# Tile 0 of the first block worked by pairs of 128-token blocks, with its result kept as rows of tokens

**Profile.** How to read it: one execution, slowest core, us unless ns; L and a number is a source line. 1 busy time by engine, 2 the same in 40 slices (tenths; PEclk the granted TensorE clock), 3 DMA queues, 4 the chain that set the end, 5 groups by cost and what they waited for, 6 DMA issues and landing times.

```text
span 388.5 us, 6173 instructions; the slowest of 8 cores (381.7 to 388.5 us)
## 1 busy us (share of the span) xinstructions
PE 349.3 (90%) x2356; PEld 247.1 (64%) x2356; DVE 230.7 (59%) x504; ACT 205.4 (53%) x365; POOL 122.8 (32%) x150
## 2 busy tenths in 40 slices
PE   7686988999999998989987799999888998999995
PEld 7445465767587777855444366889533443699994
DVE  1469187876578676278986555373589860243321
ACT  2362824665655555534546564556306687745452
POOL 4232732200001044746232136436300000165653
PEclk9999999999999999999999789999789999999999
DMA  7998000000050000810000000009100000000000
GB/s 140 311 284 248 0 2 1 0 2 0 1 72 2 0 0 22 198 25 4 1 4 1 2 0 1 2 2 219 26 1 3 2 5 3 3 0 15 2 2 14
DMA packets 14345, 15.68 MB, mean 40 GB/s; under 512 B 1542, under 2 KB 11318, under 8 KB 14070
## 3 DMA queue, kind: packets, MB, share of 16 engines
q1 hardware_dynamic: 13884, 14.82, 14.8%
q10 hardware_dynamic: 432, 0.47, 0.6%
HBM read 12.61 MB, written 2.67 MB: 39 GB/s over the span
## 4 chain that ended last, share of the span: by engine, by line
PE 46%; DVE 17%; ACT 9%; issue 5%; DMA 4%; POOL 3%; SPq 2%; POOLq 0%; DVEq 0%; ACTq 0%
PE ps L810 7%; PE ps L812 7%; PE ps L811 7%; PE ps L851 4%; PE ps L929 3%; DMA q_all<-qd 3%; DVE negp L1537 3%; PE ps L853 3%; PE ps L852 3%; DVE hid L1471 3%; PE ps L1018 3%; ACT h_hi L1206 3%; PE ps L986 2%; DVE ps L1531 2%; PE ps L699 2%
## 5 line engine op out<-in xcount | busy, mean ns | idle before, releaser
L686 POOL TENSOR_TENSOR h_lo<-hid,h_hi 128x512 fp32r<-128x512 f32 x62 | 79.6, 1287 | 126.3 <-ACT h_hi L1206 126.3
L1200 ACT ACTIVATE sg<-ps 128x512 f32<-128x512 f32 x88 | 52.6, 598 | 82.3 <-PE ps L812 82.2
L810 PE MATMUL ps<-xn_hi,w_hi 128*128 128x512 f32 (+1 forms) x256 | 93.2, 364 | 1.8 <-DVE hid L1471 1.3
L1471 DVE TENSOR_TENSOR hid<-sg,ps 128x512 f32<-128x512 f32 x88 | 59.9, 682 | 50.7 <-PE ps L812 48.2
L811 PE MATMUL ps<-xn_lo,w_hi 128*128 128x512 f32 (+1 forms) x256 | 87.0, 340 | 0.0
L812 PE MATMUL ps<-xn_hi,w_lo 128*128 128x512 f32 (+1 forms) x256 | 86.9, 339 | 0.0
L1206 ACT CAST h_hi<-hid 128x512 fp32r<-128x512 f32 x96 | 58.9, 614 | 12.3 <-DVE hid L1471 12.2
L810 PEld LDWEIGHTS ps<-xn_hi,w_hi 128*128 128x128 f32 x256 | 48.6, 190 | 16.2 <-issue 6.9
L812 PEld LDWEIGHTS ps<-xn_hi,w_lo 128*128 128x128 f32 x256 | 48.7, 190 | 5.6
L811 PEld LDWEIGHTS ps<-xn_lo,w_hi 128*128 128x128 f32 x256 | 48.7, 190 | 5.2 <-issue 1.2
L851 PE MATMUL ps<-h_hi,w_hi 128*128 128x512 f32 (+1 forms) x128 | 46.9, 367 | 4.6 <-POOL h_lo L686 3.4
(11 more groups left out here) (168 smaller groups left out, 427.7 us busy)
## 6 DMA issues: line engine op xcount, KB each, us to landing
w_raw<-in_Wg SPq DMA_DIRECT2D x4, 512.0 KB, 10.4
w_raw<-in_Wu SPq DMA_DIRECT2D x4, 512.0 KB, 8.9
w_raw<-in_Wd SPq DMA_DIRECT2D x4, 512.0 KB, 10.9
k_all<-kd SPq DMA_DIRECT2D x4, 256.0 KB, 4.3
kd<-k_part SPq DMA_DIRECT2D x2, 384.0 KB, 2.8
q_all<-qd SPq DMA_DIRECT2D x4, 192.0 KB, 6.0
x<-in_hidden SPq DMA_DIRECT2D x2, 256.0 KB, 5.9
rinv<-in_rinv SPq DMA_DIRECT2D x1, 512.0 KB, 11.0
```

The costliest lines, as they stand in the source:

```text
L686: g.tensor_tensor(h_lo[:, k % H_BUFS, :], hid[:, k % 4, :], h_hi[:, k % H_BUFS, :].bitcast(F32), ALU.subtract).then_inc(f["hlo_pool"], 1)
L810: pe.matmul(dst[:, at], w_hi[m][:, w], x_hi[:, tok], start=True, stop=False)
L1200: a.activation(sg[:, k % 2, :], gate_bank(k), ACT.Silu).then_inc(f["gated"], 1)
L1471: v.tensor_tensor(hid[:, k % 4, :], sg[:, k % 2, :], up_bank(k), ALU.mult).then_inc(f["prod"], 1)
```

**Old kernel.**

- time, median of 3 runs: 397.9 us (392.89 to 399.9)
- profiled execution, its own time: 390.31 us
- its span, the slowest of 8 cores: 388.5 us (381.7 to 388.5)
- busy: PE, PEld, DVE, ACT, POOL: 90%, 64%, 59%, 53%, 32%
- granted clock, in 40 slices: tenths 9 or more in 38, 7 in two (slices 25 and 29)
- low part of the hidden tile, POOL (62) and DVE (34): 1287 and 723 ns each
- chain that ended last, by engine: PE 46%, DVE 17%, ACT 9%, issue 5%, DMA 4%, POOL 3%

**Task.**

```python
x = x + hybrid(layernorm(x))          # the first block
x = x + ffn(layernorm(x))             # 8 experts: silu(x Wg) * (x Wu) Wd, summed
x = x + attention(layernorm(x))       # 16 heads of 8
x = x + ffn(layernorm(x))

def hybrid(x):
    x = x + conv(ln(x))               # grouped causal convolution, 4 taps
    h = ln(x); q, k, v = h Wq + bq, h Wk + bk, h Wv + bv
    pooled_q = cumsum(q) / (1, 2, 3, ...)
    pooled_k = cumsum(pooled_q * k) / (1, 2, 3, ...)
    x = x + pooled_k * v
    return x + (gelu(ln(x) Wb + bb) Wu + bu)
```

**Modification.** Tile 0's transposes are spread over two banks each, two blocks to a bank, and signalled by pairs. The combined root of the input norm is taken first and by itself, and VectorE scales both versions of the tile (`both`, `tok`). `h2` and `h3` are made half by ScalarE, half by VectorE. T9 adds its two summands in PSUM; a second pair of banks collects x, the block's sum (`a2`, now with the bias) and the down product with tokens on the partitions, in place of y, T13 and x1 of tile 0. Also: an Identity activation loads ScalarE's table first; two loads (`rinv`, boom weights) are issued later; fewer `keep_warm` products; T7 of tile 1 comes between up products, norm9 of tile 0 before the second tile's statistics; one low part of the weights on GpSimd comes earlier; the attention's result (`o_out`) is copied one place later, and VectorE makes the last step's low part. The core of the diff:

```diff
-VECTOR_LOW = tuple(range(CH)) + (FIRST_STEP[TILES] + 2, FIRST_STEP[TILES] + 3)
+VECTOR_LOW = tuple(range(CH)) + (FIRST_STEP[TILES] + 2, FIRST_STEP[TILES] + 3, STEPS - 1)
...
+TOKEN_BANKS, FEATURE_BANKS, SUM_BANKS, UP_BANKS, FIRST_V_BANK = (0, 2), (4, 7), (3, 1), (0, 2), 4
+PAIR = SUB // 2
...
-        done = first + per - 1 + later[-1]
+        done = first + per - 1 + VALUES_LATER
...
-WARM_FIRST = (20, 5, 8, 13, 8, 4)
+WARM_FIRST = (14, 2, 6, 2, 8, 4)
...
+        def token_block(banks, j):
+            return bank(banks[j // PAIR])[:, j * P:(j + 1) * P]
...
-            sp.dma_start(rinv[:], ap["rinv"].to_broadcast([P, S])).then_inc(s["rinv_loaded"], 16)
-            sp.dma_start(W(T_BOOM, T_CONV - T_BOOM), ap["first"][:, T_BOOM * P:T_CONV * P]).then_inc(s["boom_loaded"], 16)
...
+                    if (r, m) == (0, 1):
+                        sp.dma_start(rinv[:], ap["rinv"].to_broadcast([P, S])).then_inc(s["rinv_loaded"], 16)
+                    if (r, m) == (1, 0):
+                        sp.dma_start(W(T_BOOM, T_CONV - T_BOOM), ap["first"][:, T_BOOM * P:T_CONV * P]
+                                     ).then_inc(s["boom_loaded"], 16)
...
+                if lo == 0:
+                    link(g.tensor_tensor(lnx[:, L_BOTH, lo:hi], tmpx[:, 1, lo:hi], half[:, lo:hi], ALU.pow))
+                    link(g.tensor_tensor(lnx[:, L_RSTD, lo:hi], tmpx[:, 0, lo:hi], half[:, lo:hi], ALU.pow))
+                    return
...
             pool.wait_ge(s["a_n5"], SUB)
             low_part(0, 0)
             inner_norm(2, "a_mv9", 0, False)
+            pool.wait_ge(s["a_n9"], SUB)
+            low_part(0, 1)
             inner_norm(4, "a_mv5", 1, False)
-            pool.wait_ge(s["a_n9"], SUB)
             pool.wait_ge(s["a_n5"], BLK)
-            low_part(0, 1)
             low_part(0, 2)
             low_part(1, 0)
             roots(f, 0, SUB, SUB, mv, lnw)
...
+            def transposed_pair(b, banks, src, one_more=None):
+                for j in range(SUB):
+                    if banks[j // PAIR] == b:
+                        if one_more is not None:
+                            pe.wait_ge(one_more, j + 1)
+                        mm = pe.transpose(token_block(banks, j), src[:, j * P:(j + 1) * P], ident[:])
+                return mm
+            def added_pair(b, banks, src, stop):
+                for j in range(SUB):
+                    if banks[j // PAIR] == b:
+                        mm = pe.matmul(token_block(banks, j), src[:, j * P:(j + 1) * P], ident[:],
+                                       start=False, stop=stop and j % PAIR == PAIR - 1)
+                return mm
+            def added_pairs(banks, src):
+                for b in banks:
+                    mm = added_pair(b, banks, src, False)
+                return mm
...
+                if name == "T1h":
+                    for j in range(SUB):
+                        if u == 0:
+                            pe.wait_ge(s["a_tokh"], j + 1)
+                        elif j == 0:
+                            pe.wait_ge(s["a_toka"], SUB)
+                        at = slice(u * NT + j * P, u * NT + (j + 1) * P)
+                        mm = pe.transpose(bank((1, 6)[u])[:, j * P:(j + 1) * P], hc_tok[:, at], ident[:])
+                    mm.then_inc(s["a_Th"], 1)
+                if name == "T1a":
                     pe.wait_ge(s["a_tokd"], SUB * (u + 1))
-                    pe.wait_ge(s["a_toka"], SUB * (u + 1))
-                    transpose4(bank((0, 5)[u]), a0_tok[:, sl])
-                    transpose4(bank((1, 6)[u]), hc_tok[:, sl]).then_inc(s["a_T"], 1)
+                    transpose4(bank((0, 5)[u]), a0_tok[:, sl]).then_inc(s["a_Ta"], 1)
...
-                            pe.wait_ge(s["a_copyD"], 1)
-                    mm = pe.matmul(dst, W(T_CONV + c), hT[:, u * NT + c:u * NT + c + NT],
+                    mm = pe.matmul(bank(2) if u == 0 else dst, W(T_CONV + c), hT[:, u * NT + c:u * NT + c + NT],
                                    start=(c == 0), stop=(c == TAPS - 1))
...
-                    transpose4(dst, a0T[:, sl]).then_inc(s["a_T5"], 1)
+                    if u == 0:
+                        for b in TOKEN_BANKS:
+                            transposed_pair(b, TOKEN_BANKS, a0T).then_inc(s["a_T5"], 1)
+                    else:
+                        transpose4(dst, a0T[:, sl]).then_inc(s["a_T5"], 1)
...
-                    pe.wait_ge(s["a_n5"], SUB * (u + 1))
-                    transpose4(dst, a0_tok[:, sl]).then_inc(s["a_T7"], 1)
-                if name == "q":
+                    if u == 0:
+                        for b in FEATURE_BANKS:
+                            transposed_pair(b, FEATURE_BANKS, a0_tok, s["a_n5"]).then_inc(s["a_T7"], 1)
+                    else:
+                        pe.wait_ge(s["a_n5"], SUB * (u + 1))
+                        transpose4(dst, a0_tok[:, sl]).then_inc(s["a_T7"], 1)
+                if name == "q" and u == 0:
+                    pe.wait_ge(s["qkv_loaded"], 16)
+                    pe.wait_ge(s["a_h2"], 1)
+                    pe.matmul(dst[:, 0:NQ], W(T_Q), h2[:, 0:NQ], start=True, stop=True)
+                    pe.wait_ge(s["a_h2v"], 1)
+                    pe.matmul(dst[:, NQ:NT], W(T_Q), h2[:, NQ:NT], start=True, stop=True).then_inc(s["a_q"], 1)
+                if name == "q" and u == 1:
                     pe.wait_ge(s["a_h2"], u + 1)
-                    if u == 0:
-                        pe.wait_ge(s["qkv_loaded"], 16)
                     from_hidden(dst, T_Q, sl).then_inc(s["a_q"], 1)
                 if name == "k":
                     from_hidden(other, T_K, sl).then_inc(s["a_k"], 1)
                 if name == "v":
-                    pe.wait_ge(s["a_cumq"], u + 1)
-                    from_hidden(dst, T_V, sl).then_inc(s["a_v"], 1)
-                if name == "T9":
+                    if u:
+                        pe.wait_ge(s["a_cumq"], u + 1)
+                    from_hidden(dst if u else bank(FIRST_V_BANK), T_V, sl).then_inc(s["a_v"], 1)
+                if name == "T9" and u == 0:
+                    pe.wait_ge(s["a_cumq"], 1)
+                    for i, b in enumerate(TOKEN_BANKS):
+                        pe.matmul(bank(b)[:, i * NQ:(i + 1) * NQ], ident[:], zcol[:].to_broadcast([P, NQ]), start=True,
+                                  stop=False)
+                    added_pairs(TOKEN_BANKS, a0T).then_inc(s["a_T9_input"], 1)
+                    pe.wait_ge(s["a_vq"], 1)
+                    for b in TOKEN_BANKS:
+                        added_pair(b, TOKEN_BANKS, pq, True).then_inc(s["a_T9"], 1)
...
+                    for i, b in enumerate(SUM_BANKS):
+                        pe.matmul(bank(b)[:, i * NQ:(i + 1) * NQ], ident[:], xs(i * PAIR, PAIR), start=True, stop=False)
+                    pe.wait_ge(s["a_a2"], 1)
+                    added_pairs(SUM_BANKS, a0T)
...
                 if name == "T10":
-                    pe.wait_ge(s["a_n9"], SUB * (u + 1))
-                    transpose4(dst, a0_tok[:, sl]).then_inc(s["a_T10"], 1)
+                    if u == 0:
+                        for b in FEATURE_BANKS:
+                            transposed_pair(b, FEATURE_BANKS, a0_tok, s["a_n9"]).then_inc(s["a_T10"], 1)
+                    else:
+                        pe.wait_ge(s["a_n9"], SUB * (u + 1))
+                        transpose4(dst, a0_tok[:, sl]).then_inc(s["a_T10"], 1)
...
+                    if u == 0 and c == 0:
+                        pe.wait_ge(s["boom_loaded"], 16)
                         pe.wait_ge(s["a_h3"], 1)
-                        pe.wait_ge(s["boom_loaded"], 16)
-                    elif c < 2:
-                        pe.wait_ge(s["a_h3"], 2)
+                        pe.matmul(bank(UP_BANKS[0])[:, 0:NQ], W(T_BOOM), h2[:, 0:NQ], start=True, stop=True)
+                        pe.wait_ge(s["a_h3v"], 1)
+                        pe.matmul(bank(UP_BANKS[0])[:, NQ:NT], W(T_BOOM), h2[:, NQ:NT], start=True, stop=True
+                                  ).then_inc(s["a_up"], 1)
...
+                        if u == 0 and c >= 2:
+                            pe.wait_ge(s["a_hid0"], c - 1)
...
+                if name == "down" and u == 0:
+                    pe.wait_ge(s["a_hid0"], c + 1)
+                    for j in range(SUB):
+                        mm = pe.matmul(token_block(SUM_BANKS, j), gel_first[:, c, j * P:(j + 1) * P], W(T_DOWN + c),
+                                       start=False, stop=(c == 3 and j % PAIR == PAIR - 1))
+                        if c == 3 and j % PAIR == PAIR - 1:
+                            mm.then_inc(s["a_dn"], 1)
...
-            step("T1", 0)
+            step("T1h", 0)
             keep_warm(WARM_FIRST[1])
-            for k in range(TAPS):
+            step("conv", 0, 0)
+            step("T1a", 0)
+            for k in range(1, TAPS):
                 step("conv", 0, k)
             step("T5", 0)
-            step("T1", 1)
+            step("T1h", 1)
             step("conv", 1, 0)
```

(164 more changed lines are left out.)

31 lines of the change are left out of this document (12 added, 19 removed).

**Forecast.** Tile 0's chain of small operations, with no engine full, was taken to bound the first block; gains of 8.9 us, minus about 2, plus 0.5, net 7.4: 390.5 from 397.9, taken as 389 us, range 383 to 395.

**After the run.**

| | before | after |
|---|---|---|
| time, median of 6 runs each | 392.05 us (389.62 to 399.9) | 384.91 us (384.3 to 395.36) |
| profiled execution, its own time | 390.31 us | 385.13 us |
| its span, the slowest of 8 cores | 388.5 us (core 6) | 383.3 us (core 3) |

A forecast was written before the change was run, and what follows sets the result against it.

The forecast's parts named there:

- the first block: Up to about 54 of 388.5 us, one chain of small tile 0 operations; nearly everything the change shortens lies there.
- input stage, up to the convolution's sum: First block's start: combined root first at half width, earlier scaling; sum begins at about 13.9 instead of 17.68, gain 3.8 us.
- from there to the result's statistics (3.3 + 2.2 - 0.8 - 2): Pairs, split h2/h3, second-tile moves save 3.3; statistics straight after down 2.2; T7 and narrow down products cost 0.8; waiting 2.
- last step's low part on VectorE: Last expert step: making its low part on VectorE gives 0.5 us.
- The second tile's transposes T7 inside the up products: Before the last up product, T7 waits for roots behind GpSimd's 2.3 us low part; about 2 us back.
- The overlapped last transposes: End of the first block: overlapping the last transposes gives 0.4 us.
- The way to slower: Fewer warming products halve the granted clock in conv, up and down: some 13 us, giving 403 us; chance of slower 0.05.
- The level: Whole kernel: 397.9 us before gives 390.5; since the profiled execution took only 390.3, 389 us was taken.

**Why the prediction was wrong in its parts, and near in its net.**

**The main cause of the gain is the one line that the prediction gave no term: the copy of the attention's result one place later.** Alone in the kernel before, that line took 397.47 us to 393.77, and 3.6 us off the mean span of four undisturbed cores; with everything else of the change and without it, 2.2 us were gained there. A mark in each of the kernel's 96 expert steps shows where: the 24 steps from step 48 to step 72 (counted from 0), among which the first tile's attention runs, took 86.28 to 88.91 us on the eight cores before, 83.73 to 83.80 after, and 86.63 to 90.27 with the line put back. TensorE had stood idle twice there, for 2.11 and for 2.24 to 2.36 us, before the transposes of a result that ScalarE copied only after a pair of exponentials. Now an expert product that needs nothing of it stands ahead. On the one core whose granted clock had not fallen the waits alone made 2.55 us; on the others 1.3 to 2.6 us of fallen clock came on top.

The step that failed is the first: that the change acts on the first block, up to 54 us. The diff's line on `o_out` acts at 178 to 266 us, and the profile before had shown the place, as its first slices of low granted clock, 7 and 8 tenths from 214 to 233 us. The first block, for which the prediction summed up 6.9 us, gave 1.65 on a core that held the full clock there.

The prediction's net of 7.4 us stands beside a measured 6.3, but that is luck: two misses nearly cancel. Its steps, with core 0, at full clock in the first block in both traces:

| step of the prediction | predicted, us | core 0, us |
|---|---|---|
| input stage, up to the convolution's sum | 3.8 | 2.23 |
| from there to the result's statistics (3.3 + 2.2 - 0.8 - 2) | 2.7 | 2.01 |
| from there to the first expert input's low part | 0.4 | -0.69 |
| from there to the first expert step's product | 0 | -1.90 |
| first block | 6.9 | 1.65 |
| steps 48 to 72, the copy's line | 0 | 3.92 |
| last step's low part on VectorE | 0.5 | 0.52 (median of the cores) |

Core 0's whole span is 6.6 us shorter; the 0.5 us that the table leaves lies in the steps between.

- **The input stage, 3.8 us: right mechanism, size off.** The root of half the width, the scaling ahead of the second tile's statistics and the early taps (the convolution's products) all came. The size was read from the slowest core, whose second tile arrived late enough to hold the scaling up to 10.76 us; there the gain was 3.05. On core 0 the scaling had begun at 8.10, and the gain was 2.23. On six of the eight it was 1.6 to 2.6.
- **The second tile's transposes T7 inside the up products, about 2 us back: right size, wrong cause.** TensorE waits 1.56 us there on core 0. The prediction put it down to the low part that GpSimd works between norm9 (the first tile's last inner norm) and the second tile's roots. That low part ended at 35.36 us, and the second tile's statistics, for which the roots wait, themselves ended only at 35.06: it held the roots up by at most 0.3 us. The rest is VectorE's own order, with those statistics behind norm9 and h3, its half of the up products' input; this is read from the trace and was not tried. With T7 moved between the down products the wait was gone and the way from norm9 to the statistics was 1.78 us shorter; 1.2 to 1.6 us of it reached the end.
- **The overlapped last transposes, 0.4 us: failed.** They turn the first expert input and wait for its norm block by block now, and this could have gained. But on TensorE sixteen warming products (1.95 us) and v of the second tile (1.02) stand ahead of them, and though the norm began at 45.58 and ended at 46.70, they ran at 47.36. So 0.69 us was lost instead; the cause is argued from the trace, not tried.
- **Nothing expected between the first input's low part and the first product: this step failed most within the first block.** The new order put the second tile's mean (meanq) behind the low part on VectorE, and with it shifted GpSimd's next low part so that it runs beside a scan on VectorE. The way grew from 2.94 to 4.83 us on every core. With meanq alone put back ahead, it was 2.59, the scan took 1.28 instead of 2.73 us, and the mean span was 1.7 to 2.1 us lower.
- **The last step's low part, 0.5 us: right.** From the last `hid` to the end it is 7.70 to 7.72 us before and 7.17 to 7.21 after.
- **The way to slower, the clock at half in conv, up and down, 13 us: it came, in small.** On three of eight cores the granted clock fell to 0.50 around the convolution, on core 3 from 18 to 24 us; that core, whose lead at the first product is 0.22 us where the seven others have 1.2 to 1.9, ended as the slowest. The up and down products kept their pace.
- **The level.** The prediction took 7.4 us off 397.9, the median of three runs, and then chose 389, between the 390.5 of that sum and what the profiled execution's 390.31 would have given, 382.9. Six runs put the kernel before at 392.05, so the 389 stands only 3.1 us below it, where 392.05 - 7.4 would have been 384.65, beside the 384.91 measured.

What stays open is how the gains of the two moves, some 2 us for meanq and 1.2 to 1.6 for T7, would add up if both were made together; they were measured one at a time.

**What to carry to other kernels.**

Where an engine that works in program order idles for a result, with ready work standing behind it, move the waiting work one place back before shortening anything; a slice of fallen clock on the page says where to look. A block shortened on its chain is worth only what is left of it at the block's far end: follow the lead from mark to mark, and when the order of one engine changes, look at what the other engines now run beside what. Read a step's size from several cores, since the slowest may be slow at that step for a reason of its own.

**What the runs showed of the hardware that was not expected.**

**A VectorE scan beside a GpSimd operation.** The same scan of 128x512 took 1.22 to 1.28 us by itself and 2.73 with a GpSimd subtraction of 128x1024 beside it for 1.64 of them. In the kernel before, it met the subtraction's tail for some 0.5 us and took 1.64. The second expert step's low part of the hidden tile, a VectorE operation with both inputs in SBUF, took 1.74 us on core 0 after with 1.19 of them beside the next subtraction, and 0.69 by itself. So each time nearly as much was added as the two overlapped. One such operation that had begun before the subtraction (the low part of the attention's weights) kept its 0.55 us, and the subtraction took 2.56 or 2.57 instead of 2.37 to 2.41. In the same traces an operation with one input from PSUM and one from SBUF took 0.74 or 0.75 us beside the subtraction, and 0.75 elsewhere. The Trainium skill says in "GPSIMD Engine Reference", section "Specifications", that GpSimd's way to SBUF is shared with VectorE, with contention for VectorE instructions with two SBUF inputs; the scan has two, and the traces agree.

**The granted clock does not fall alike on cores that do the same work.** The new early fall, core 3 with the whole change, by stretches (us, then busy time of PE, PEld, DVE, ACT, POOL, then PEclk):

```profile
14.00:18.00 4.00, 1.51 (x9) 0.84 (x8) 3.02 (x14) 2.23 (x5) 1.78 (x5) 0.94 1.02 299
18.00:20.00 2.00, 1.75 (x2) 0.73 (x3) 1.36 (x4) 1.12 (x2) 0.47 (x2) 0.50 1.02 315
20.00:24.00 4.00, 4.00 (x13) 2.76 (x12) 1.24 (x2) 2.36 (x3) 2.15 (x1) 0.50 0.88 275
```

TensorE was busy for 1.51 of 4 us, then the clock stood at its half level, 1.2 GHz. Cores 2, 3 and 6 show 0.50 from 18 to 20 us; the other five, with the same program, stay at 1.00. How much TensorE had worked did not tell them apart: from 14 to 18 us core 2 was busy for 2.17 us and fell, core 4 for 1.70 and did not. In the first tile's attention of the kernel before, with TensorE idle for 2.11 and 2.24 to 2.36 us on every core, seven fell and core 5 did not.
